# Fewer warming matmuls behind the lookups, tables in four loads, and a weight sum moved to GpSimd

## The edit

One warming matmul more is issued ahead of the spreads. Behind the lookups, one is issued at once and one after the second group of gathers has landed. Before, there were two at once, three behind groups of gathers and two behind the picks. The small tables come in four loads and no longer in three, and the first holds one batch of lookups, not two. The sum of the two halves of `w0_both` is done by GpSimd behind its last gather, not by VectorE ahead of the last pick.

```diff
--- before.py
+++ after.py
@@ -56,7 +56,7 @@
 SPAN = 2 * P
 SPREAD = COLS // P
 SPREADS = -(-LOOKUPS // SPREAD)
-LOOK_LOADS = ((0, 2), (2, 4), (4, 6))
+LOOK_LOADS = ((0, 1), (1, 3), (3, 5), (5, 6))
 ONE_HOT_BY_ACT = (1, 3)
 PICKS = ((0, 1), (2, 3), (4, 5))
 SPREADS_AT = {0: (0, 1, 2, 3), 1: (4,)}
@@ -64,7 +64,7 @@
 W1_LOADS = ((0, 2), (2, 3), (3, 4))
 LOW_PIECES = 2
 
-WARM_FIRST, WARM = 1, 2
+WARM_FIRST, WARM = 2, 1
 GATHER_ENDS = (F - 4, F - 3, F - 2, F - 1, F)
 
 REST_TURNS_AT = {2: (0, 1, 2), 3: (3, 4)}
@@ -462,6 +462,8 @@
             pool.wait_ge(idx_loaded, NDMA)
             for f in range(LOOKUPS, F):
                 gather(f)
+            pool.wait_ge(w0_loaded, NDMA)
+            nc.gpsimd.tensor_tensor(w0, w0, w0_both[:, 1, :, :], ALU.add).then_inc(w0_summed, 1)
             for k in range(4):
                 if k == 1:
                     pool.wait_ge(z0_made, HALF_MADE[0])
@@ -786,9 +788,6 @@
             one_hot_chunk(4)
             dve.wait_ge(pick_made, len(batch))
             for k in range(len(PICKS)):
-                if k == len(PICKS) - 1:
-                    dve.wait_ge(w0_loaded, NDMA)
-                    nc.vector.tensor_tensor(w0, w0, w0_both[:, 1, :, :], ALU.add).then_inc(w0_summed, 1)
                 pick(k)
 
 
@@ -986,15 +985,11 @@
                 ins.then_inc(look_filled, 1)
 
             warm(WARM, ps_0)
-            for k in range(len(GATHER_ENDS) - 2):
-                pe.wait_ge(gathered[k], NDMA * (GATHER_ENDS[k] - (GATHER_ENDS[k - 1] if k else LOOKUPS)))
-                warm(1, ps_0)
-
-
-            pe.wait_ge(rows_picked, len(PICKS) - 1)
+            pe.wait_ge(gathered[1], NDMA * (GATHER_ENDS[1] - GATHER_ENDS[0]))
             warm(1, ps_0)
+
+
             pe.wait_ge(rows_picked, len(PICKS))
-            warm(1, ps_0)
             for j in range(U0):
                 turn_ahead(j)
             pe.wait_ge(gathered[-1], NDMA * (F - GATHER_ENDS[-2]))
```

## What the kernel has to compute

```python
e = jnp.stack([tbl_f[ids[:, f]] for f in range(32)], axis=1)      # (1024, 32, 32)
def _cin_forward(inputs, filters):                                # filters: (1,1024,128), (1,4096,128)
    x0 = inputs
    prev = inputs
    outs = []
    for W in filters:
        z = jnp.einsum('bhd,bmd->bhmd', x0, prev)
        b, h, m, d = z.shape
        z = z.reshape(b, h * m, d)
        cur = jax.nn.relu(jnp.einsum('bpd,pn->bnd', z, W[0]))
        prev = cur
        outs.append(cur)
    return jnp.sum(jnp.concatenate(outs, axis=1), axis=-1)        # (1024, 256)
z = _cin_forward(e, (filter_0, filter_1))
h = jnp.concatenate([z, dense_ctx], axis=1)
h = jnp.maximum(h @ W_top1 + b_top1, 0.0)
h = jnp.maximum(h @ W_top2 + b_top2, 0.0)
y = h @ W_top3
```

## Baseline

| | us |
|---|---|
| time before, median of 3 runs (271.64 to 271.82) | 271.69 |
| the profiled execution's own time | 269.13 |
| its span on the slowest core, core 7 | 267.0 |
| spans of cores 0 to 3 | 261.8, 260.4, 262.0, 261.2 |
| spans of cores 4 to 6 | 264.3, 266.7, 264.7 |
| TensorE busy, core 7 | 250.3 (94%) |
| VectorE busy, core 7 | 231.6 (87%) |
| GpSimd busy, core 7 | 195.3 (73%) |
| ScalarE busy, core 7 | 184.7 (69%) |

### One profiled run, no edit

How to read it: one execution, slowest core, us unless ns; L and a number is a source line. 1 busy time by engine, 2 the same in 40 slices (tenths; PEclk the granted TensorE clock), 3 DMA queues, 4 the chain that set the end, 5 groups by cost and what they waited for, 6 DMA issues and landing times.

```text
span 267.0 us, 3720 instructions; the slowest of 8 cores (260.4 to 267.0 us)
## 1 busy us (share of the span) xinstructions
PE 250.3 (94%) x1068; PEld 186.9 (70%) x1068; DVE 231.6 (87%) x415; ACT 184.7 (69%) x656; POOL 195.3 (73%) x126
## 2 busy tenths in 40 slices
PE   6747999999999999999999999999999999999985
PEld 2747476866875886588667866686768676888984
DVE  6415575996999899989998999899989998999992
ACT  3503075975975897779767976798679966999602
POOL 5763372798598489948994898489957996798950
PEclk9986999999999999999999999999999999999999
DMA  6994019883000970088008000600000000000000
GB/s 117 300 317 147 1 59 270 252 224 130 0 1 7 246 281 1 0 235 295 2 1 216 0 4 0 198 19 2 0 0 0 1 1 2 1 0 0 2 0 0
DMA packets 8469, 22.28 MB, mean 83 GB/s; under 512 B 1457, under 2 KB 1714, under 8 KB 8066
## 3 DMA queue, kind: packets, MB, share of 16 engines
q1 hardware_dynamic: 8032, 21.84, 27.9%
q0 software_dynamic: 416, 0.21, 0.4%
q10 hardware_dynamic: 2, 0.00, 0.0%
HBM read 21.25 MB, written 0.80 MB: 83 GB/s over the span
## 4 chain that ended last, share of the span: by engine, by line
DVE 43%; PE 33%; issue 19%; DMA 3%; ACT 0%; SPq 0%; DVEq 0%
DVE parts L625 15%; DVE y L637 11%; PE ps_a L949 9%; PE ps_d L949 8%; DVE z L695 8%; DVE parts L615 5%; PE ps L898 4%; PE ps_a L984 4%; DMA looked<-in_small_tables 3%; PE ps L955 2%; PE ps_d L984 2%; DVE acc L718 2%; PE ps L916 1%; DVE xs L659 1%; PE ps_d L1063 1%
## 5 line engine op out<-in xcount | busy, mean ns | idle before, releaser
L495 ACT ACTIVATE pools<-ps_a,rows 128x128 f32<-128x128 f32 x620 | 166.3, 434 | 39.7 <-PE ps_a L949 39.4
L425 POOL TENSOR_TENSOR paired_sum<-pools 128x1024 f32<-128x1024 f32 x31 | 74.8, 2412 | 39.5 <-ACT pools L495 39.5
L625 DVE SCALAR_TENSOR_TENSOR parts<-ps_d,rows,parts 128x128 f32<-128x128 f32 x248 | 68.2, 341 | 7.6 <-PE ps_d L949 7.3
L637 DVE TENSOR_REDUCE y<-parts 128x128 f32<-128x1024 f32 x31 | 62.1, 2004 | 0.0
L949 PE MATMUL ps_a<-wh,yh 128*128 128x512 f32 x155 | 60.4, 390 | 0.0
L949 PE MATMUL ps_a<-wl,yh 128*128 128x512 f32 x155 | 59.4, 407 | 0.4 <-ACT yh L535 0.4
L949 PE MATMUL ps_a<-wh,yl 128*128 128x512 f32 x155 | 56.4, 394 | 0.0
L434 POOL TENSOR_TENSOR folded_sum<-paired_sum 128x512 f32<-128x512 f32 x31 | 48.0, 1547 | 2.4
L444 POOL TENSOR_TENSOR parts<-folded_sum,pools 128x512 f32<-128x512 f32 x31 | 45.8, 1479 | 2.4
L695 DVE TENSOR_TENSOR z<-xs,xp 128x1024 f32<-128x1024 f32 (+1 forms) x21 | 44.5, 2119 | 0.0
L949 PE MATMUL ps_d<-wl,yh 128*128 128x512 f32 x93 | 39.2, 421 | 0.0
(11 more groups left out here) (103 smaller groups left out, 184.8 us busy)
## 6 DMA issues: line engine op xcount, KB each, us to landing
xs<-x_dram SPq DMA_DIRECT2D x28, 256.0 KB, 4.5
w_plain<-in_filter SPq DMA_DIRECT2D x1, 2048.0 KB, 11.6
looked<-x_last SPq DMA_DIRECT2D x1, 2048.0 KB, 12.4
looked<-in_small_tables SPq DMA_DIRECT2D x2, 960.0 KB
xp<-x_dram SPq DMA_DIRECT2D x7, 256.0 KB, 3.4
parts<-in_filter SPq DMA_DIRECT2D x1, 1024.0 KB
parts<-in_filter SPq DMA_DIRECT2D x2, 512.0 KB
w<-in_w_top SPq DMA_DIRECT2D x2, 512.0 KB, 6.0
```

The source lines that it names most:

```text
L425: nc.gpsimd.tensor_tensor(paired_sum[:, :, :], pools[:, e % 2, 0:n, :], pools[:, e % 2, n:2 * n, :], ALU.add).then_inc(paired, 1)
L495: ins = nc.scalar.activation(pools[:, e % 2, HB * a + i, :], ps_a[number % A_RING][:, i * N:(i + 1) * N], ACT.Copy, scale=rows[:, x:x + 1])
L625: ins = nc.vector.scalar_tensor_tensor(out=parts[:, e, i, :], in0=bank[:, i * N:(i + 1) * N], scalar=rows[:, x:x + 1], in1=parts[:, e, i, ...
L637: nc.vector.tensor_reduce(y1[:, e, :], parts[:, e, 0:PART_UNITS, :].rearrange("p u n -> p n u"), AX.X, ALU.add).then_inc(reduced, 1)
```

## Forecast, written ahead of the run

The start on the slowest core was taken as bound by TensorE's chain of lookups, seven warming matmuls and turning. Up to 2.6 us removed, less about 0.6, made a likeliest gain of 1.9 us: 269.8 us, range 267.9 to 272.1.

## Measured

Change in run time: -1.0%.

| | us | ratio to the kernel before |
|---|---|---|
| before, median of 5 runs in this comparison (271.3 to 271.82) | 271.64 | |
| changed, median (fastest 268.36) | 269.04 | 0.9896, 95% interval 0.9879 to 0.9913 |

The changed kernel is 2.6 us or 1.0% faster. That is inside the stated range of 267.9 to 272.1 and on the forecast side. One of its five executions took 295.05 us, with cores 4 to 7 at a mean clock of 0.82 to 0.83, and the ratios in this document leave out every execution in which one die (cores 0 to 3 or 4 to 7) ended over 1% later than the other at a lower clock. The profiled execution of the changed kernel took 268.66 us, and its slowest core was core 5.

A forecast was written before the change was run, and what follows sets the result against it.

The forecast's parts named there:

- the forecast side: Whole kernel: the change makes it faster, chance 0.68, against 0.13 for within 0.2% and 0.19 for slower.
- Seven warming matmuls held the turning up by up to 2.6 us on the slowest core: TensorE behind the lookups: with two warming matmuls left, ending at 29.1 us, ahead of 30.72, up to 2.6 us go.
- The later stages keep the shift: Stages behind the start, slowest core: they keep the earlier start, since none has slack there; no separate size.
- 0.6 us are given back: At the turning: GpSimd's splitting of the weights would run beside VectorE's next product, costing about 0.6 us, an estimate.
- The smaller first load and the second warming matmul in front are worth nothing: Kernel start: batch 0 begins a little before 8.33 us, but spreads are held up and TensorE starves; counted as nothing.
- Moving the weight sum to GpSimd is worth nothing: Ahead of the last pick: VectorE did the sum while waiting for the lookups, so moving it gains nothing.
- The strongest way to end slower: Ahead of the turning, all cores: clock falls to half, costing some 3 us against 2 gained, about 273.0 us; slower 0.19.
- The slack counted on for the faster cores: Cores that finish lookups early: longer TensorE gaps there, but 2.3 to 6.6 us in hand by their spans.

## Review

### Why the prediction was right

**The main cause.** The changed kernel took 269.04 us against 271.64 us, and 267.62 against 271.1 us when measured once more. The gain is the removal of five warming matmuls that stood between the end of the lookups and the turning of the first products on the slowest cores. With this part alone the kernel took 267.94 us, beside 271.26 us for the kernel before. With the head of the change alone (the second warming matmul ahead of the spreads and the tables in four loads), and all seven warming matmuls kept, it took 271.08 us. With the head, the moved weight sum and five warming matmuls in place of seven or two, it took 268.89 us, so the time rises with their number.

**Seven warming matmuls held the turning up by up to 2.6 us on the slowest core.** Right. On core 7 the turning started 2.51 us behind the half product before and at its end after the change, and on core 5 it started 2.77 us earlier than before.

**The later stages keep the shift.** Right. With the shorter warming alone, core 7 began the turning 1.98 us earlier than before (31.25 against 33.23 us) and its span was 2.0 us shorter (265.0 against 267.0 us), with the same 1.63 us for the MLP's 14 matmul instructions in both.

**0.6 us are given back, as GpSimd's splitting of the weights runs beside VectorE's next product.** This step failed: nothing was given back. The product was slowed by 0.2 us only (0.84 us on core 7 of the kernel before, 1.04 us on core 5 of the changed one), and VectorE waits for ScalarE behind it, so its wait shrank by the same 0.2 us (1.02 to 0.82 us). From the start of the turning to the next turning it took 5.95 us before (33.23 to 39.18 us, core 7) and 5.85 us after (29.86 to 35.71 us, core 5). With nothing taken back, the forecast would have been some 0.6 us lower, about 269.2 us. That 269.04 us was measured is partly luck: the profile of that measurement has stretches at a granted clock of 0.81 in the second layer, around which 1.3 to 1.7 us were lost on cores 5 and 7, and the later runs, whose profiles have no such stretch, put the gain at 3.3 to 3.6 us (267.94 with the shorter warming alone and 267.66 with the weight sum back on VectorE, against 271.26; 267.62 for the changed kernel against 271.1). That is more than the 2.5 to 2.8 us seen at the turning, and where the surplus comes from stays open. The clock in the MLP at the end blurs it: its 14 matmul instructions took 1.63 us on the slowest core of some profiles and 2.3 to 3.1 us in others, with seven warming matmuls behind the lookups as well as with five or two.

**The smaller first load and the second warming matmul in front are worth nothing.** Right in the sum, wrong in the way. They do bring the first batch of lookups forward, by 1.1 us at its start and 2.6 us at its end (to 9.29 from 11.87 us on core 7, with the head alone), where I had expected the second warming matmul to hold the spreads up. The spreads were hardly held up: the first one starts at 4.43 us on core 7 of the changed kernel, against 4.31 before. And the batch itself ran faster behind two warming matmuls, in 2.05 us and not 3.54. The lead is lost between 12 and 22 us, where TensorE waits for nothing that the profile shows while the DMA engines are full. With the head put back to one warming matmul and three loads, the kernel took 267.73 us against 267.62.

**Moving the weight sum to GpSimd is worth nothing.** Right. VectorE did it while it waited for the lookups. On GpSimd it takes 1.54 us from 18.45 us on core 5, and GpSimd then waits until 22.69 us for its next work. With the sum back on VectorE the kernel took 267.66 us.

**The strongest way to end slower was a fall of the clock to half ahead of the turning on all cores.** It came on cores 0 to 3, and not on cores 4 to 7. On core 0 TensorE was busy for 0.37 us between 20 and 22 us, the granted clock was 0.50 from 22 to 28 us, and the turning took 1.30 us and not 0.71. It used up that core's lead of 1.3 us. The cores whose lookups ended last had an idle stretch of only 1.6 us, and they turned and ran the first layer's unit at 1.00. On core 0 TensorE had stood idle for 2.07 us ahead of the second warming matmul at 21.63 us, and stood idle for 2.28 us again ahead of the turning. With five warming matmuls behind the lookups, cores 0 to 3 kept their clock and ended at 260.0 to 261.8 us, and the kernel took 268.89 us: that clock alone did not set the time. The slack counted on for the faster cores (2.3 to 6.6 us by their spans) was nearly used up in the first measurement of the changed kernel, though: cores 1 to 3 ended at 266.0 to 266.5 us beside 266.7 us on core 5, and in two of its other executions the slowest core was core 2 (267.1 us) or core 3 (266.4 us). In the profile of the second measurement, without the stretches at 0.81, cores 0 to 3 ended at 261.2 to 263.0 us.

### What to carry to other kernels

A warming matmul costs the time by which it outlasts the wait that it bridges, so the number of them is to be set by the core that comes last, not by the one that waits longest. A part that gives an engine a lead is worth only what is left of the lead at the next wait that all paths share; look there first. When two profiles of one core each disagree with the timed medians, compare the granted clock slice by slice before explaining the difference by the code.

### What the runs showed of the hardware

- Cores 4 to 7 and cores 0 to 3 are not alike in the first 27 us. In the kernel before, the warming behind the lookups starts at 19.3 to 21.0 us on cores 0 to 3 and at 23.9 to 27.2 us on cores 4 to 7, and on the latter TensorE stands idle between lookups in pieces of up to 1.9 us, which the profile calls issue: it shows nothing that TensorE waits for. It falls where the DMA share is 0.9 to 1.05. Whether late blocks of instructions cause it is not shown. The Trainium skill (Runtime: NRT & Kernel Launch, Instruction fetch mechanics) says that each sequencer fetches its instructions through a DMA queue of its own. The page of the profile shows two instruction queues (q8 and q14), and no run here took the load off them.
- The recorded clock is no guide in the first microseconds. It reads 1.00 from 0 to 8 us in the kernel before, yet the first warming matmul's two instructions took 1.06 and 1.22 us, while later ones took 0.59 us. With a second one behind it the first batch of lookups took 2.05 us (cores 0, 5 and 7 of three kernels), without it 3.54 to 3.76 us (the same cores of three kernels).
- A granted clock of 0.81 can come over a whole die for some 15 us in the middle of a kernel and stay away when the same kernel runs again. Around it 1.3 us were lost on core 5 and 1.7 us on core 7.
